# Fewer small VectorE steps in a four-stage attention and FFN pipeline on one core

## The chip, the cores and the metric

The kernel runs on one core of one Trainium2 chip. The metric is the device time in microseconds (us). Three timed runs of the kernel before gave 976.89, 979.91 and 981.96 us, median 979.91 us. TensorE (PE), VectorE (DVE), ScalarE (ACT) and GpSimd (POOL) work side by side, each in its own written order, and meet at semaphores.

## What is computed

The input is x of shape 32 x 256 x 128: 32 sequences of 256 tokens and 128 features. Every sequence passes four blocks, each with a residual and a layer norm ahead of it:

```
x = x + attn_a(layernorm(x))   # 16 heads of 8, window of 32 keys, q and k rms-normed per head
x = x + ffn(layernorm(x))      # fp4_linear gate and up to 352, silu(gate)*up, fp4_linear down to 128
x = x + attn_b(layernorm(x))   # one causal head of 128
x = x + ffn(layernorm(x))

rmsnorm(x, w):      x / sqrt(max(mean(x*x), eps) + eps) * w
attn_b(e):          Q = e @ W_Q; K = e @ W_K; V = e @ W_V
                    softmax(causal(Q @ K.T * 128**-0.5)) @ V
fp4_quant(x):       scale = max|x| over blocks of 16 / 6; round x/scale to the FP4 grid; times scale
```

## The kernel before

**Turns.** A sequence is two tiles of 128 tokens (i = 0, 1). The kernel is a software pipeline written out by hand: turn t works on attention A's first half of sequence t (LAG_A1 = 0), attention A's second half of sequence t-1, the first FFN of sequence t-2 (c = 0), attention B of sequence t-3 and the second FFN of sequence t-4 (c = 1). There is no loop on the chip: `all_turns` writes the instructions of all 39 turns, and on each engine `turn` calls the steps in one fixed order. `T1` and `T2` in it are views of the turn that lie one and two turns back, so a step called with T2 belongs to a pipeline slot that began one turn earlier than a step called with T1. A step is written only if its sequence exists (`on`). Every dependency is a semaphore in `done`, and `T.wait(event, lag, per, at)` waits for the count that it has after `at` of its `per` increments for this sequence. Engines run their instructions strictly in the written order, so a step whose wait is not met holds up all that stands behind it.

**Attention A's maximum.** Scores of a tile lie in two PSUM banks `ps_s[0]` and `ps_s[1]` (b = 0, 1). VectorE's `smax` (line 811) takes the negated maximum of each window from one bank into 8 columns of `mx`; `smax_part1` (line 818) rounds it to bf16 and `smax_part2` (line 822) takes the rest, again in bf16. TensorE's `shift` (lines 1164 to 1170) then adds both parts back into the same bank with two matmuls, after which ScalarE's `exp` (line 532) reads it. Each of these steps exists once per tile and bank.

**Where they stand.** TensorE calls `shift(0, 0)` after `v` and ahead of `h_transpose(c=0, i=1)`, `a_x_transpose` and `down(0, 1)` (lines 1365 to 1369). VectorE calls `smax(0, 0)`, `b_residual`, `a_residual`, `smax_part1(0, 0)`, `f_stats(0)`, `smax_part2(0, 0)`, `smax(0, 1)`, `f_residual(0, 0)`, `h_up(1)`, `smax_part1(0, 1)`, `h_round(1)`, `smax_part2(0, 1)` (lines 1025 to 1037). `h_up` and `h_round` are the two rounding passes of the FFN's hidden layer over 128x704 elements (lines 719 and 722).

**The inverse root.** For the rms norm of q and k, 64 values a partition, VectorE computes x**-0.5 by an integer seed (line 845) and three Newton steps of three instructions each (`newton_a`, `newton_b`, `newton_y`, lines 848 to 861). POOL's `qk_normed` (line 433) waits for the last.

**The rest that is touched.** `stats` (line 689) has bn_stats, a wait, a memset of a 128x1 scratch tile, bn_aggr; `o_guarded` (line 982) has the same memset ahead of copy_predicated. In attention B, `b_max` gives the negated maximum, `b_max_scaled` (line 948) multiplies it by the softmax scale, and `b_exp` (line 624) uses scale and bias.

Of the kernel before, what the change touches and what calls it, by code (L numbers as in the profile page):

```python
# [44 lines left out]
ALU = mybir.AluOpType  # L45
# [49 lines left out]
def build(nc, x_dram, wq, bq, wk, bk, wv, bv, wo, bo, qn_w, kn_w, W_Q, W_K, W_V, w_gate, w_up, w_down, out_dram):  # L95
# [14 lines left out]
    NW = L // QD  # L110
    A_SCALE = float(HD) ** -0.5
    B_SCALE = float(D) ** -0.5
# [6 lines left out]
    with ExitStack() as ctx:  # L119
        def sb(name, shape, dt=F32):  # L120
            return ctx.enter_context(nc.sbuf_tensor(name, shape, dt))
# [4 lines left out]
        def sem(name):  # L126
# [38 lines left out]
        zeros = sb("zeros", [P, L])  # L165
        scratch = sb("scratch", [P, 1])

# [10 lines left out]
        ms, ms_x = sb("ms", [P, NR]), sb("ms_x", [P, NR])  # L178
        rs_y = sb("rs_y", [P, 4, NR])
        rs_a = sb("rs_a", [P, NR])  # L180
        rs_b = sb("rs_b", [P, NR])
        qk_n = sb("qk_n", [P, TILES, 2, D])
        v_win = sb("v_win", [P, V_RING, NW, HP, 2, VW])
# [53 lines left out]
        b_nm = sb("b_nm", [P, TILES])  # L237
        b_bias = sb("b_bias", [P, TILES])
        b_p = sb("b_p", [P, 3 * P])
# [16 lines left out]
            v_ps v_evac qk_t_ps q_t k_st s_half s_ps mx mx1 mx2 s_shift p pt_ps pt pv a2_vec o_t_ps o_t a_out y1  # L256
            b_vec b_aggr b_ve b_rstd b_nb b_xn b_xt_ps b_xt b_tv_ps b_tv b_s_ps b_bias b_p b_pt_ps b_pt b_out y3""".split()
# [4 lines left out]
        A1_STEPS = "stats ms x y0 a0 b0 y1 a1 b1 y2 a2 b2 y3".split()  # L262
        A2_STEPS = "o_rs o_n o_bad o_ok".split()
# [58 lines left out]
        def _(pool):  # L322
# [110 lines left out]
            def qk_normed(T):  # L433

                T.wait(done["a1_vec"], LAG_A1, len(A1_STEPS), A1_STEPS.index("y3") + 1)
                T.wait(done["qk_t_ps"], LAG_A1 + 1)
                pool.tensor_tensor(qk_n[:].rearrange("p i a (h d) -> p (i a h) d", d=HD),
                                   qk_c[:].rearrange("p i a (h d) -> p (i a h) d", d=HD),
                                   rs_y[:, 3].unsqueeze(2).to_broadcast([P, NR, HD]), ALU.mult
                                   ).then_inc(done["qk_n"], 1)  # L440
# [28 lines left out]
        def _(act):  # L469
# [154 lines left out]
            def b_exp(T):  # L624
                T.wait(done["b_bias"], LAG_B)
                T.wait(done["b_pt_ps"], LAG_B + 1)
                T.wait(done["b_vec"], LAG_B + 1, len(B_STEPS))
                for i in range(TILES):
                    act.activation(b_p[:, i * P:i * P + P * (i + 1)], ps_m[:, i * P:i * P + P * (i + 1)], ACT.Exp,
                                   bias=b_bias[:, i:i + 1], scale=B_SCALE, accum_out=b_sum[:, i:i + 1]  # L630
                                   ).then_inc(done["b_p"], 1)
# [56 lines left out]
        def _(dve):  # L688
            def stats(T, s, lag, x, bn, mv, vec, steps, event, per=1):
# [7 lines left out]
                T.wait(done[vec], lag, len(steps), steps.index("stats") + 1)  # L697
                dve.memset(scratch[:], 0.0)
                for i in range(TILES):
# [113 lines left out]

            def smax_part1(T, i, b):

                T.wait(done["s_shift"], LAG_A2 + 1, 2 * TILES, 2 * i + b + 1)
                T.wait(done["mx"], LAG_A2, 2 * TILES, 2 * i + b + 1)
                dve.tensor_copy(mx1[:, i, b * 8:b * 8 + 8], mx[:, i, b * 8:b * 8 + 8]).then_inc(done["mx1"], 1)

            def smax_part2(T, i, b):  # L820
                T.wait(done["mx1"], LAG_A2, 2 * TILES, 2 * i + b + 1)
                dve.tensor_tensor(mx2[:, i, b * 8:b * 8 + 8], mx[:, i, b * 8:b * 8 + 8], mx1[:, i, b * 8:b * 8 + 8],
                                  ALU.subtract).then_inc(done["mx2"], 1)

# [22 lines left out]

            def newton_a(T, j):
# [5 lines left out]
            def newton_b(T, j):  # L854
                a1_step(T, f"a{j}")
                dve.scalar_tensor_tensor(rs_b[:], rs_a[:], -0.5, ms_x[:], ALU.mult, ALU.mult).then_inc(done["a1_vec"], 1)

            def newton_y(T, j):
                a1_step(T, f"b{j}")
                dve.scalar_tensor_tensor(rs_y[:, j + 1], rs_b[:], 1.5, rs_y[:, j], ALU.add, ALU.mult  # L860
                                         ).then_inc(done["a1_vec"], 1)
# [86 lines left out]
            def b_max_scaled(T):  # L948
                T.wait(done["b_vec"], LAG_B, len(B_STEPS), B_STEPS.index("nm") + 1)
                T.wait(done["b_p"], LAG_B + 1, TILES)  # L950
                dve.tensor_scalar(b_bias[:], b_nm[:], B_SCALE, None, ALU.mult).then_inc(done["b_bias"], 1)

# [40 lines left out]
            def turn(T):  # L993
                TE, T1, T2 = T.later(-1), T.later(1), T.later(2)
                if T2.on(LAG_A1): newton_b(T2, 1)
                if T2.on(LAG_F[0]): gate(T2, 0, 1)
                if T2.on(LAG_F[0]): h(T2, 0, 1)
                if T2.on(LAG_A1): newton_y(T2, 1)
                if T2.on(LAG_F[0]): h_max(T2, 0)
                if T2.on(LAG_A1): newton_a(T2, 2)  # L1000
                if T2.on(LAG_F[0]): h_scales(T2, 0)
                if T2.on(LAG_A1): newton_b(T2, 2)
                if T2.on(LAG_F[0]): h_inverse(T2, 0)
                if T2.on(LAG_A1): newton_y(T2, 2)
                if T1.on(LAG_A1): a_stats(T1)
# [69 lines left out]
        def _(pe):  # L1075
# [338 lines left out]
```

## Time and profile before

| quantity | value |
|---|---|
| median of 3 runs | 979.91 us |
| lowest and highest run | 976.89 and 981.96 us |
| profiled execution, its own time | 976.28 us |
| its span, first to last instruction | 974.5 us |
| mean granted TensorE clock | 0.95 |
| instructions | 33128 |

The busy shares are averages over the span. The pipeline fills until about 125 us and drains from about 889 us; between them all four engines repeat one pattern per turn. The rows further below are taken from that stretch, mostly from the turn between 425 and 452 us. All rows come from the one profiled execution. A start time is in us from the span's start, the second number of a timeline row is its length, and square brackets hold the idle time of the engine ahead of it and what released it.

### The profile page before, as it was taken

Reading aid. Unit: us, or ns where it says so; the run is one execution under the profiler, and the core shown is the slowest. Engines: PE = TensorE matmul, PEld = TensorE weight load, DVE = VectorE, ACT = ScalarE, POOL = GpSimd, SP = SyncE. Lnnn points to the kernel's source line nnn. Section 1 sums busy time; section 2 is a strip of 40 time slices with the busy share of each in tenths; the row PEclk is TensorE's granted clock in tenths of the full one; section 3 lists DMA queues with packets and bytes.
Section 4 is the critical chain, followed back from the end, with each engine's and each line's share of the span. In section 5 each row is a group of like instructions: output and inputs, shape, how many; then the busy total and the mean of one; then the engine's idle time right before and its main releaser. Section 6 shows DMA issues by size and latency. Waiting matters only on the chain.

```text
span 974.5 us, 33128 instructions
## 1 busy us (share of the span) xinstructions
PE 850.4 (87%) x12145; PEld 599.5 (62%) x12145; DVE 815.4 (84%) x2875; ACT 666.2 (68%) x1516; POOL 499.2 (51%) x890
## 2 busy tenths in 40 slices
PE   2778999899999999999999999999899999987754
PEld 1445666666666666666666766666666666665542
DVE  6566799898999989998999989999889999988632
ACT  1556577777787777777777777777777777775431
POOL 3233356555555646655555545665555555655321
PEclk9889899999999999999999999999999999999765
DMA  2000000000000000000000000000000000000000
GB/s 79 2 7 2 2 12 13 3 13 13 14 13 13 13 13 12 4 13 13 13 14 12 13 13 13 3 13 13 12 13 14 12 13 13 5 4 7 7 6 11
DMA packets 20386, 11.79 MB, mean 12 GB/s; under 512 B 1600, under 2 KB 20224, under 8 KB 20224
## 3 DMA queue, kind: packets, MB, share of 16 engines
q1 hardware_dynamic: 19648, 9.40, 3.4%
q8 instruction: 98, 1.61, 0.7%
q14 instruction: 64, 0.52, 0.2%
q10 hardware_dynamic: 576, 0.26, 0.1%
HBM read 5.46 MB, written 4.19 MB: 10 GB/s over the span
## 4 chain that ended last, share of the span: by engine, by line
PE 49%; issue 16%; POOL 13%; DVE 8%; ACT 1%; POOLq 0%; DVEq 0%; ACTq 0%
PE ps_m L1077 10%; PE ps_s L1077 7%; PE ps_g L1077 7%; PE ps_u L1077 5%; PE ps_a L1077 4%; PE ps_x L1077 4%; PE ps_pt L1179 4%; POOL f_rstd L387 3%; PE ps_x L1237 3%; PE ps_u L1230 2%; POOL f_nb L389 2%; POOL f_hq L428 2%; POOL f_xq L412 2%; POOL f_xs L403 2%; DVE y_in L962 1%
## 5 line engine op out<-in xcount | busy, mean ns | idle before, releaser
L428 POOL TENSOR_TENSOR f_hq<-f_hr,h_short 128x352 f32<-128x352 f32 x128 | 101.7, 814 | 98.0 <-DVE f_hr L722 98.0
L420 POOL TENSOR_TENSOR f_hs<-f_h,h_inv 128x704 f32<-128x704 f32 x64 | 88.7, 1386 | 118.8 <-DVE h_inv L894 118.8
L1077 PE MATMUL ps_x<-wd_t,f_ht 128*128 128x128 f32 x768 | 120.2, 297 | 6.7 <-ACT f_ht L471 6.3
L1077 PEld LDWEIGHTS ps_x<-wd_t,f_ht 128*128 128x128 f32 x768 | 107.2, 207 | 23.7 <-ACT f_ht L471 17.4
L811 DVE TENSOR_REDUCE mx<-ps_s 128x8 f32<-128x512 f32 x128 | 87.9, 687 | 25.7 <-PE ps_s L1077 24.8
L1077 PE MATMUL ps_g<-wgu_t,f_xt 128*128 128x352 f32 x256 | 100.2, 474 | 1.3 <-DVE f_g L920 0.5
L1077 PE MATMUL ps_u<-wgu_t,f_xt 128*128 128x352 f32 x256 | 99.9, 472 | 0.6 <-issue 0.6
L537 ACT ACTIVATE f_hlift<-f_hs 128x704 bf16<-128x704 f32 x64 | 50.6, 791 | 71.1 <-POOL f_hs L420 71.1
L471 ACT ACTIVATE f_ht<-ps_x 128x384 f32<-128x384 f32 x128 | 62.9, 491 | 46.3 <-PE ps_x L1237 45.5
L1237 PE MATMUL ps_x<-ident,f_hq 128*128 128x128 f32 x384 | 68.5, 290 | 18.5 <-POOL f_hq L428 15.3
L471 ACT ACTIVATE v_win<-ps_m 64x512 f32<-64x512 f32 x64 | 40.5, 632 | 63.8 <-PE ps_m L1077 63.4
L920 DVE SCALAR_TENSOR_TENSOR f_g<-f_tanh,ps_g 128x352 f32<-128x352 f32 x128 | 66.4, 519 | 18.6 <-ACT f_tanh L527 15.6
L1077 PE MATMUL ps_s<-k_st,q_t 32*32 32x256 f32 x2048 | 81.4, 386 | 0.0
L412 POOL TENSOR_TENSOR f_xq<-f_xr,x_short 128x256 f32<-128x256 f32 x64 | 39.7, 621 | 80.6 <-DVE f_xr L722 80.5
L1179 PE MATMUL ps_pt<-ident,probs 128*128 128x128 f32 x512 | 79.0, 277 | 1.7 <-ACT probs_t L471 1.6
L527 ACT ACTIVATE f_tanh<-ps_g 128x352 f32<-128x352 f32 x128 | 59.5, 465 | 29.9 <-PE ps_g L1077 29.8
L471 ACT ACTIVATE probs_t<-ps_pt 128x512 f32<-128x512 f32 x128 | 75.6, 590 | 1.9 <-PE ps_pt L1179 1.7
L1077 PE MATMUL ps_s<-mx,identb 128*128 128x512 bf16 x256 | 76.6, 381 | 0.2
L532 ACT ACTIVATE probs<-ps_s 128x512 f32<-128x512 f32 x128 | 73.9, 594 | 2.1 <-PE ps_s L1077 0.7
L1237 PEld LDWEIGHTS ps_x<-ident,f_hq 128*128 128x128 f32 x384 | 46.3, 147 | 45.0 <-POOL f_hq L428 30.1
L1179 PEld LDWEIGHTS ps_pt<-ident,probs 128*128 128x128 f32 x512 | 56.2, 140 | 27.1 <-issue 13.5
L403 POOL TENSOR_TENSOR f_xs<-f_xn,x_inv 128x256 f32<-128x256 f32 x64 | 40.6, 635 | 62.6 <-DVE x_inv L878 62.5
(173 smaller groups left out, 2270.5 us busy)
## 6 DMA issues: line engine op xcount, KB each, us to landing
x_ln<-in_L_attn_a_x_dram SPq DMA_DIRECT2D x32, 128.0 KB, 2.3
out_dram<-y_out SPq DMA_DIRECT2D x32, 128.0 KB, 1.8
ffn_raw<-in_L_ffn_w_down_dram SPq DMA_DIRECT2D x1, 176.0 KB, 4.4
ffn_raw<-in_L_ffn_w_gate_dram SPq DMA_DIRECT2D x2, 64.0 KB, 4.8
ffn_raw<-in_L_ffn_w_up_dram SPq DMA_DIRECT2D x2, 64.0 KB, 4.4
w_raw<-in_L_attn_a_wq_w_dram ACTq DMA_DIRECT2D x1, 64.0 KB, 2.2
w_raw<-in_L_attn_a_wk_w_dram ACTq DMA_DIRECT2D x1, 64.0 KB, 2.9
bias<-in_L_attn_a_wq_b_dram SPq DMA_DIRECT2D x1, 64.0 KB, 3.7
```

The costliest lines, as they stand in the source:

```text
L403: pool.tensor_tensor(f_xs[:, c].rearrange("p i (b k) -> p (i b) k", k=FP4_BLOCK), f_xn[:, c].rearrange("p i (b k) -> p (i b) k", k=FP4_BLOCK),
L412: pool.tensor_tensor(f_xq[:, c].rearrange("p i (b k) -> p (i b) k", k=FP4_BLOCK), f_xr[:, c].rearrange("p (b k) -> p b k", k=FP4_BLOCK), x ...
L420: pool.tensor_tensor(f_hs[:, c].rearrange("p (b k) -> p b k", k=FP4_BLOCK), f_h[:, c].rearrange("p i (b k) -> p (i b) k", k=FP4_BLOCK), h_ ...
L428: pool.tensor_tensor(f_hq[:, c, i, 0:FF].rearrange("p (b k) -> p b k", k=FP4_BLOCK), f_hr[:, c, i * FF:i * FF + FF].rearrange("p (b k) -> ...
L471: return act.activation(out, in_, ACT.Copy)
L527: act.activation(f_tanh[:, c, i], ps_g[:, 0:FF], ACT.Tanh).then_inc(done[f"f_tanh_{c}"], 1)
L532: act.activation(probs[:, i, b], ps_s[b][:], ACT.Exp).then_inc(done["p"], 1)
L811: dve.tensor_reduce(mx[:, i, b * 8:b * 8 + 8], ps_s[b][:].rearrange("p (a c) -> p a c", c=WIN), AX, ALU.max, negate=True).then_inc(done["m ...
L920: dve.scalar_tensor_tensor(f_g[:, c, i], f_tanh[:, c, i], 1.0, ps_g[:, 0:FF], ALU.add, ALU.mult).then_inc(done[f"f_g_{c}"], 1)
L1077: return pe.matmul(out, lhsT, rhs, start=start, stop=stop, skip_group_check=True)
L1179: z = pe.transpose(ps_pt[:, a * P:a * P + P], probs[:, i, r, a * P:a * P + P], ident[:])
L1237: z = pe.transpose(ps_x[:, k * P:k * P + P], f_hq[:, c, i, k * P:k * P + P], ident[:])
```

## The change

Five edits; the order of all other steps stays as it was on every engine.

1. `smax_part1` and `smax_part2` run once per tile, over both banks' 16 columns. The calls that stood right after a bank 0 maximum are gone; the calls that remain stand where those of bank 1 stood. Both `shift` of a tile wait for this one `mx2`.
2. The memsets of the scratch tile are gone.
3. The inverse root has one step with a cubic correction (4 instructions: `root_a`, `root_b`, `root_c`, `root_y`) and one Newton step (3), in place of three Newton steps. Its constant factor is taken into A_SCALE and into the last step's constants.
4. Attention B's scale goes into the evacuation of its weight product, once per launch; `b_max_scaled` is gone, `b_max` takes over its wait for `b_p` of the sequence before, and `b_exp` waits for `b_max` directly.
5. `newton_a(2)`, `newton_b(2)`, `newton_y(2)` are gone from the turn; `root_c(0)` follows `root_b(0)` directly.

```diff
-            def smax_part1(T, i, b):
-                T.wait(done["s_shift"], LAG_A2 + 1, 2 * TILES, 2 * i + b + 1)
-                T.wait(done["mx"], LAG_A2, 2 * TILES, 2 * i + b + 1)
-                dve.tensor_copy(mx1[:, i, b * 8:b * 8 + 8], mx[:, i, b * 8:b * 8 + 8]).then_inc(done["mx1"], 1)
-            def smax_part2(T, i, b):
-                T.wait(done["mx1"], LAG_A2, 2 * TILES, 2 * i + b + 1)
-                dve.tensor_tensor(mx2[:, i, b * 8:b * 8 + 8], mx[:, i, b * 8:b * 8 + 8], mx1[:, i, b * 8:b * 8 + 8],
-                                  ALU.subtract).then_inc(done["mx2"], 1)
+            def smax_part1(T, i):
+                T.wait(done["s_shift"], LAG_A2 + 1, 2 * TILES, 2 * i + 2)
+                T.wait(done["mx"], LAG_A2, 2 * TILES, 2 * i + 2)
+                dve.tensor_copy(mx1[:, i], mx[:, i]).then_inc(done["mx1"], 1)
+            def smax_part2(T, i):
+                T.wait(done["mx1"], LAG_A2, TILES, i + 1)
+                dve.tensor_tensor(mx2[:, i], mx[:, i], mx1[:, i], ALU.subtract).then_inc(done["mx2"], 1)
...
             def shift(T, i, b):
-                T.wait(done["mx2"], LAG_A2, 2 * TILES, 2 * i + b + 1)
+                T.wait(done["mx2"], LAG_A2, TILES, i + 1)
...
                 if T2.on(LAG_A2): a_residual(T2)
-                if T1.on(LAG_A2): smax_part1(T1, 0, 0)
                 if T1.on(LAG_F[0]): f_stats(T1, 0)
-                if T1.on(LAG_A2): smax_part2(T1, 0, 0)
                 if T1.on(LAG_A2): smax(T1, 0, 1)
                 if T2.on(LAG_F[0]): f_residual(T2, 0, 0)
                 if T2.on(LAG_F[1]): h_up(T2, 1)
-                if T1.on(LAG_A2): smax_part1(T1, 0, 1)
+                if T1.on(LAG_A2): smax_part1(T1, 0)
                 if T1.on(LAG_A1): weight_scales(T1)
                 if T2.on(LAG_F[1]): h_round(T2, 1)
-                if T1.on(LAG_A2): smax_part2(T1, 0, 1)
+                if T1.on(LAG_A2): smax_part2(T1, 0)
...
-                dve.memset(scratch[:], 0.0)
...
-                if T2.on(LAG_A1): newton_a(T2, 2)
...
-                if T2.on(LAG_A1): newton_b(T2, 2)
...
-                if T2.on(LAG_A1): newton_y(T2, 2)
...
+            def root_c(T):
+                a1_step(T, "b0")
+                dve.scalar_tensor_tensor(rs_c[:], rs_b[:], -10.0 / 3.0, rs_b[:], ALU.add, ALU.mult
+                                         ).then_inc(done["a1_vec"], 1)
...
-                copy(wqk_b[:], ps_x[:, 2 * D:3 * D]).then_inc(bw_evac, 1)
+                act.activation(wqk_b[:], ps_x[:, 2 * D:3 * D], ACT.Copy, scale=B_SCALE).then_inc(bw_evac, 1)
...
-                T.wait(done["b_bias"], LAG_B)
+                T.wait(done["b_vec"], LAG_B, len(B_STEPS), B_STEPS.index("nm") + 1)
...
-                                   bias=b_bias[:, i:i + 1], scale=B_SCALE, accum_out=b_sum[:, i:i + 1]
+                                   bias=b_nm[:, i:i + 1], accum_out=b_sum[:, i:i + 1]
```

For tile 1 the change is the same: the calls at lines 1052 and 1055 go, those at lines 1059 and 1061 stay, all of them ahead of `gate(0, 0)`.

## Rows read from the trace of the kernel before

**Rows 1.** The page, part 1: busy time and share of each engine.
```profile
PE 850.4 (87%) x12145; PEld 599.5 (62%) x12145; DVE 815.4 (84%) x2875; ACT 666.2 (68%) x1516; POOL 499.2 (51%) x890
```
**Rows 2.** Windows: length, then busy us of PE, PEld, DVE, ACT, POOL; granted clock, DMA.
```profile
425.39:452.29 26.90, 25.13 (x379) 17.93 (x380) 24.76 (x90) 20.61 (x49) 15.52 (x28) 1.00 0.04 12
452.29:480.81 28.52, 26.80 (x379) 19.55 (x379) 24.63 (x90) 20.69 (x49) 15.23 (x28) 0.94 0.04 11
454.57:457.98 3.41, 3.41 (x17) 3.35 (x17) 2.13 (x7) 0.79 (x1) 1.14 (x1) 0.50 0.02 5
...
232.00:240.00 8.00, 7.06 (x79) 5.15 (x80) 6.25 (x22) 4.65 (x11) 3.04 (x3) 0.79 0.01 3
560.00:568.00 8.00, 7.06 (x90) 5.34 (x90) 6.30 (x21) 4.32 (x11) 3.39 (x6) 0.79 0.01 2
```
**Rows 3.** Timeline of TensorE: its waits elsewhere in the turn.
```profile
425.39 0.44 PE L1322 MATMUL ps_a<-ident,o_n 128*128 128x128 f32 x2 [0.94 <-DVE o_n L985]
444.25 0.41 PE L1230 MATMUL ps_u<-ident,f_xq 128*128 128x128 f32 x2 [0.16 <-issue]
```
**Rows 4.** The chain that ended last, one piece: start, us, what.
```profile
424.90 0.45 DVE o_n L985
```
**Rows 5.** Timeline of all engines from 430.2 to 433.7 us, TensorE and ScalarE.
```profile
430.93 0.60 PE L1077 MATMUL ps_s<-mx,identb 128*128 128x512 bf16 x2
431.37 0.49 PE L1237 MATMUL ps_x<-ident,f_hq 128*128 128x128 f32 x3
432.35 0.49 ACT L471 ACTIVATE f_ht<-ps_x 128x384 f32<-128x384 f32 x1
432.47 0.41 PE L1250 MATMUL ps_m<-ident,a_xn 128*128 128x128 f32 x2 [0.60 <-ACT v_win L471]
432.73 0.87 ACT L560 ACTIVATE f_xn<-y_in,f_nb,f_rstd 128x128 f32<-128x128 f32 x2
432.89 0.94 PE L1077 MATMUL ps_x<-wd_t,f_ht 128*128 128x128 f32 x6
```
**Rows 6.** Timeline of VectorE from 429 to 433 us.
```profile
429.44 0.16 DVE L818 CAST mx<-mx 128x8 bf16<-128x8 f32 x1
429.55 0.49 DVE L695 BATCH_NORM_STATS2 f_bn<-y_in 128x6 f32<-128x128 f32 x2
...
430.11 0.06 DVE L698 MEMSET scratch<- 128x1 f32 x1
...
430.24 0.13 DVE L822 TENSOR_TENSOR mx<-mx 128x8 bf16<-128x8 f32 x1
430.29 0.68 DVE L811 TENSOR_REDUCE mx<-ps_s 128x8 f32<-128x512 f32 x1
...
431.09 0.88 DVE L719 SCALAR_TENSOR_TENSOR f_hu<-f_hlift,f_hs 128x704 f32<-128x704 bf16 x1
431.89 0.17 DVE L818 CAST mx<-mx 128x8 bf16<-128x8 f32 x1
432.01 0.89 DVE L722 SCALAR_TENSOR_TENSOR f_hr<-f_hlift,f_hu 128x704 f32<-128x704 bf16 x1
432.82 0.16 DVE L822 TENSOR_TENSOR mx<-mx 128x8 bf16<-128x8 f32 x1
```
**Rows 7.** Timeline of TensorE: bank 0's shift in turns 6 and 33.
```profile
130.81 0.60 PE L1077 MATMUL ps_s<-mx,identb 128*128 128x512 bf16 x2
867.91 0.60 PE L1077 MATMUL ps_s<-mx,identb 128*128 128x512 bf16 x2
```
**Rows 8.** Timeline: bank 1's second part of tile 1 on VectorE, then TensorE's shift.
```profile
440.67 0.16 DVE L822 TENSOR_TENSOR mx<-mx 128x8 bf16<-128x8 f32 x1
...
441.19 0.59 PE L1077 MATMUL ps_s<-mx,identb 128*128 128x512 bf16 x2
```
**Rows 9.** Groups by line on VectorE: count, busy us, mean ns.
```profile
L856 DVE SCALAR_TENSOR_TENSOR rs_b<-rs_a,ms_x 128x64 f32<-128x64 f32 x96 | 21.3, 222 | 0.2
L951 DVE TENSOR_SCALAR b_bias<-b_nm 128x2 f32<-128x2 f32 x32 | 5.2, 164 | 0.0
```

More of the change, by code:

```diff
@@ L32 @@
 RSQRT_SEED = 0x5F3759DF
+ROOT_LIFT = 8.0 / 3.0
 FP4_BLOCK = 16
@@ L110, in build @@
     NW = L // QD
-    A_SCALE = float(HD) ** -0.5
+    A_SCALE = float(HD) ** -0.5 / ROOT_LIFT ** 2
     B_SCALE = float(D) ** -0.5
@@ L165, in build @@
         zeros = sb("zeros", [P, L])
-        scratch = sb("scratch", [P, 1])
         x_ln = sb("x_ln", [P, X_RING, TILES, D])
@@ L178, in build @@
         ms, ms_x = sb("ms", [P, NR]), sb("ms_x", [P, NR])
-        rs_y = sb("rs_y", [P, 4, NR])
+        rs_y = sb("rs_y", [P, 3, NR])
         rs_a = sb("rs_a", [P, NR])
         rs_b = sb("rs_b", [P, NR])
+        rs_c = sb("rs_c", [P, NR])
         qk_n = sb("qk_n", [P, TILES, 2, D])
@@ L237, in build @@
         b_nm = sb("b_nm", [P, TILES])
-        b_bias = sb("b_bias", [P, TILES])
         b_p = sb("b_p", [P, 3 * P])
@@ L256, in build @@
             v_ps v_evac qk_t_ps q_t k_st s_half s_ps mx mx1 mx2 s_shift p pt_ps pt pv a2_vec o_t_ps o_t a_out y1
-            b_vec b_aggr b_ve b_rstd b_nb b_xn b_xt_ps b_xt b_tv_ps b_tv b_s_ps b_bias b_p b_pt_ps b_pt b_out y3""".split()
+            b_vec b_aggr b_ve b_rstd b_nb b_xn b_xt_ps b_xt b_tv_ps b_tv b_s_ps b_p b_pt_ps b_pt b_out y3""".split()
         for c in range(2):
@@ L260, in build @@
                 h_inv f_hs f_hlift f_hr f_hq f_gate f_up f_tanh f_g f_h f_ht_ps f_ht f_down y_out""".split()]
-        A1_STEPS = "stats ms x y0 a0 b0 y1 a1 b1 y2 a2 b2 y3".split()
+        A1_STEPS = "stats ms x y0 a0 b0 c0 y1 a1 b1 y2".split()
         A2_STEPS = "o_rs o_n o_bad o_ok".split()
@@ L433, in qk_normed @@
             def qk_normed(T):
-                T.wait(done["a1_vec"], LAG_A1, len(A1_STEPS), A1_STEPS.index("y3") + 1)
+                T.wait(done["a1_vec"], LAG_A1, len(A1_STEPS), A1_STEPS.index("y2") + 1)
                 T.wait(done["qk_t_ps"], LAG_A1 + 1)
@@ L438, in qk_normed @@
                                    qk_c[:].rearrange("p i a (h d) -> p (i a h) d", d=HD),
-                                   rs_y[:, 3].unsqueeze(2).to_broadcast([P, NR, HD]), ALU.mult
+                                   rs_y[:, 2].unsqueeze(2).to_broadcast([P, NR, HD]), ALU.mult
                                    ).then_inc(done["qk_n"], 1)
@@ L846, in seed, with root_a @@
                                   ).then_inc(done["a1_vec"], 1)
-            def newton_a(T, j):
+            def root_a(T, j):
                 a1_step(T, f"y{j}")
@@ L852, in newton_a, with root_b, root_y @@
                 dve.tensor_tensor(rs_a[:], rs_y[:, j], rs_y[:, j], ALU.mult).then_inc(done["a1_vec"], 1)
-            def newton_b(T, j):
+            def root_b(T, j):
                 a1_step(T, f"a{j}")
[L856 to L860, printed above, removed]
+                dve.scalar_tensor_tensor(rs_b[:], rs_a[:], (1.0, -0.5 / ROOT_LIFT ** 2)[j], ms_x[:], ALU.mult, ALU.mult
+                                         ).then_inc(done["a1_vec"], 1)
+            def root_c(T):
+                a1_step(T, "b0")
+                dve.scalar_tensor_tensor(rs_c[:], rs_b[:], -10.0 / 3.0, rs_b[:], ALU.add, ALU.mult
+                                         ).then_inc(done["a1_vec"], 1)
+            def root_y(T, j):
+                a1_step(T, ("c0", "b1")[j])
+                dve.scalar_tensor_tensor(rs_y[:, j + 1], (rs_c, rs_b)[j][:], (5.0, 1.5)[j], rs_y[:, j], ALU.add, ALU.mult
                                          ).then_inc(done["a1_vec"], 1)
@@ L943, in b_max @@
                 T.wait(done["b_s_ps"], LAG_B)
+                T.wait(done["b_p"], LAG_B + 1, TILES)
                 for i in range(TILES):
@@ L946, in b_max @@
                 z.then_inc(done["b_vec"], 1)
[L948 to L951, printed above, removed]
             def b_sums(T):
@@ L983, in o_guarded @@
                 a2_step(T, "o_bad")
-                dve.memset(scratch[:], 0.0)
                 dve.copy_predicated(o_n[:].rearrange("p a d -> p (a d)"), o_bad[:], zeros[:]).then_inc(done["a2_vec"], 1)
@@ L994, in turn @@
                 TE, T1, T2 = T.later(-1), T.later(1), T.later(2)
-                if T2.on(LAG_A1): newton_b(T2, 1)
+                if T2.on(LAG_A1): root_b(T2, 1)
                 if T2.on(LAG_F[0]): gate(T2, 0, 1)
                 if T2.on(LAG_F[0]): h(T2, 0, 1)
-                if T2.on(LAG_A1): newton_y(T2, 1)
+                if T2.on(LAG_A1): root_y(T2, 1)
                 if T2.on(LAG_F[0]): h_max(T2, 0)
-                if T2.on(LAG_A1): newton_a(T2, 2)
                 if T2.on(LAG_F[0]): h_scales(T2, 0)
-                if T2.on(LAG_A1): newton_b(T2, 2)
                 if T2.on(LAG_F[0]): h_inverse(T2, 0)
-                if T2.on(LAG_A1): newton_y(T2, 2)
                 if T1.on(LAG_A1): a_stats(T1)
@@ L1009, in turn @@
                 if T2.on(LAG_F[0]): h_up(T2, 0)
-                if T2.on(LAG_B): b_max_scaled(T2)
                 if T2.on(LAG_F[1]): gate(T2, 1, 1)
@@ L1051, in turn @@
                 if T1.on(LAG_F[1]): x_max(T1, 1)
-                if T1.on(LAG_A2): smax_part1(T1, 1, 0)
                 if T1.on(LAG_A1): ms_eps(T1)
                 if T1.on(LAG_F[1]): x_scales(T1, 1)
-                if T1.on(LAG_A2): smax_part2(T1, 1, 0)
                 if T1.on(LAG_A2): smax(T1, 1, 1)
@@ L1058, in turn @@
                 if T1.on(LAG_F[1]): x_inverse(T1, 1)
-                if T1.on(LAG_A2): smax_part1(T1, 1, 1)
-                if T1.on(LAG_A1): newton_a(T1, 0)
-                if T1.on(LAG_A2): smax_part2(T1, 1, 1)
+                if T1.on(LAG_A2): smax_part1(T1, 1)
+                if T1.on(LAG_A1): root_a(T1, 0)
+                if T1.on(LAG_A2): smax_part2(T1, 1)
                 if T1.on(LAG_F[0]): gate(T1, 0, 0)
                 if T2.on(LAG_F[1]): f_residual(T2, 1, 1)
-                if T1.on(LAG_A1): newton_b(T1, 0)
+                if T1.on(LAG_A1): root_b(T1, 0)
+                if T1.on(LAG_A1): root_c(T1)
                 if T1.on(LAG_F[0]): h(T1, 0, 0)
-                if T1.on(LAG_A1): newton_y(T1, 0)
+                if T1.on(LAG_A1): root_y(T1, 0)
                 if T1.on(LAG_F[1]): x_up(T1, 1)
-                if T1.on(LAG_A1): newton_a(T1, 1)
+                if T1.on(LAG_A1): root_a(T1, 1)
                 if T1.on(LAG_F[1]): x_round(T1, 1)
```

## Prediction, written before the changed kernel was run

> **What bounds the kernel now.** I read the busy shares first [rows 1]: TensorE (PE) 87%, VectorE (DVE) 84%. Neither is full, so the turn has to be read. The windows come next [rows 2]: a turn of 26.90 us holds 25.13 us of PE work and 24.76 us of DVE records. Those DVE records overlap: a 128x8 cast that lasts 0.16 us is followed by the next start after 0.11 us [rows 6]. PE's work does not fold like that and leaves 1.77 us. The PE timeline names nearly all of it: 0.94 us ahead of `o_transpose`, where PE waits for DVE's `o_n` [rows 3], 0.60 us ahead of `a_x_transpose`, where it waits for ScalarE's `v_win` [rows 5], and 0.16 us ahead of `x_transpose(1)` [rows 3]. So PE paces most of the turn in its own order, and DVE decides at a few points. What matters of this change is whether it moves one of those points. It makes one.
>
> A second thing is in the windows [rows 2]. The turn after 452.29 lasts 28.52 us, 1.62 us more, with the same instructions; its mean granted clock is 0.94, and the stretch from 454.57 has 0.50, that is 1.2 GHz instead of 2.4. PE is busy for all 3.41 us of it. Ahead of it lay the 0.94 us wait for `o_n`. There are four such falls while the pipeline is full (the first and the last stretch of 8 us that show them stand in rows 2), though the 0.94 us wait comes every turn.
>
> **The change, part by part.**
>
> *One split for both banks, tile 0: the term that decides.* Before, `shift(0, 0)` on PE needs only bank 0's `mx2`, which DVE issues at 430.24, 0.13 us long, so ready at 430.37; PE reaches the shift at 430.93 [rows 5, 6], 0.56 us of slack. After, it needs the one `mx2` of the tile, and that call stands where bank 1's stood: behind `smax(0, 1)`, `f_residual(0, 0)`, `h_up(1)`, part 1 and `h_round(1)`. In the trace that place is 432.82 plus 0.16, ready at 432.98 [rows 6]. Ahead of it three things are gone: bank 0's part 1 (429.44 to 429.55, 0.11 us), bank 0's part 2 (430.24 to 430.29, 0.05 us), and the memset in `f_stats` (0.06 us long; 0 to 0.06 us of path, as the wait for bn_stats stays; I take 0.04). That is 0.20 us, so `mx2` is ready at 432.78. From DVE's end to PE's start is 0.04 us, as at `o_n` (424.90 + 0.45, PE at 425.39) [rows 4, 3]. PE starts the shift at 432.82, not 430.93: a wait of 1.89 us.
>
> What stands behind it on PE: `h_transpose(0, 1)`, `a_x_transpose`, `down(0, 1)`, `shift(0, 1)`, `qk`, everything. Some is covered. Before, `h_transpose` ran 431.37 to 431.86, but its evacuation on ScalarE started only at 432.35 behind `v_win`, and `down` at 432.89 [rows 5]. After, ScalarE is free: the shift takes 0.44 us to the next start, transposes 0.49, hand-over 0.04, evacuation 0.49, hand-over 0.05, so `down` starts at 432.82 + 1.51 = 434.33, 1.44 us later. The 0.60 us wait for `v_win` is gone, and about 0.4 us between `a_x_transpose` and `down` takes its place. ScalarE's `f_xn` stands right behind that evacuation (432.73 before) and moves by 1.43 us too; DVE's `x_max` waits for it, then POOL and the second half of the turn. So PE, ScalarE and DVE are late by the same 1.44 us, and from here PE has only 0.16 us of waits until the `o_n` wait. That wait is a chain PE, DVE, PE, and moves along whole. The next turn starts 1.44 us late.
>
> *Tile 1.* The split now comes after both maxima, but ahead of `gate(0, 0)`; in the trace bank 1's `mx2` is ready at 440.67 + 0.16 = 440.83 and PE starts `shift(1, 0)` at 441.19 [rows 8], 0.36 us of slack, and DVE is no later relative to PE. 0 us; at worst 0.1.
>
> *Memsets, 5 a turn.* Each 0.06 us [rows 6]. The one in `o_guarded` lies on the `o_n` path: I take 0.03 us off (0 to 0.06). The others lie ahead of POOL's roots or beside PE work.
>
> *Root and attention B's scale.* Each turn issues two 128x64 steps less (of nine, seven are left), 0.22 us long [rows 9], and one step of 0.16 us in attention B [rows 9]. While PE sets the pace they buy time only where DVE is late for PE: at most the 0.16 us before `x_transpose(1)`; bounds 0 and 0.16, I take 0.09, and 0.05 for the two memsets on the way to `x_transpose(0)` (0 to 0.12). `qk_normed` on POOL comes earlier, but PE's use of it is a turn's length away. In the fill, where the chain runs alone, two steps of 0.22 us plus hand-over: 0.5 us once. The scale in the weights is one instruction of the same size.
>
> *Sum.* Per turn 1.44 - 0.03 - 0.09 - 0.05 = 1.27 us (bounds 1.1 to 1.5). It applies where `h_up(1)` and `h_round(1)` stand between: turns 6 to 33, 28 turns, shifts from 130.81 to 867.91 [rows 7]. In the four turns ahead of them those two are missing and the wait is small: 0. 28 x 1.27 = 35.6, less 0.5: 35.1 us.
>
> *The clock.* A full turn now holds 1.89 us of wait after `v`, 0.4 us soon after, and 0.94 us before `o_n`. The trace shows falls in 4 of 28 turns with the 0.94 us wait, none prices the longer one. Bounds: 4 falls as now (0 us), or one every turn, 24 more x 1.62 = 38.9 us. I take one turn in two, 14 falls: 10 x 1.62 = 16.2 us, because the new wait is twice the one that goes with falls now.
>
> The profiled execution took 976.3 us (span 974.5), so 976.3 + 35.1 + 16.2 = 1027.6. The median of the runs shown is 3.6 us above that execution; I put the same on top: 1031 us.
>
> **Rivals.**
>
> *R1, the wait without more falls.* For: falls now come in only one turn of seven. Against: the new wait is twice as long. 976.3 + 35.1 + 3.6 = 1015 us.
>
> *R2, a fall every turn.* 976.3 + 35.1 + 38.9 + 3.6 = 1054 us. For: after the wait come transposes, another 0.4 us of wait, and later the `o_n` wait. Against: the four turns between two falls. The Trainium skill, TensorE: Matmul & The Clock Gate, HAM oscillation, describes a kernel whose matmuls are repeatedly cut by waits and where the clock drops back each time round; by that rule R2 is what happens. The trace agrees that waits and falls go together, but not that each wait brings one.
>
> *R3, DVE sets the pace, faster.* The place is DVE's own order: if DVE were behind everywhere, PE's waits would be its shadow and the new wait would be taken up by them. The thirteen instructions gone and one added per turn sum to 5 x 0.06 + 4 x 0.16 + 2 x 0.22 + 0.16 = 1.5 us of records [rows 6, 9]; by their steps, 0.05 to 0.13 us each, about 1.0. 32 x 1.0 to 1.5 gives 32 to 48 us off, 932 to 948 us. It decides only if PE's 1.89 us are covered, and PE has 0.60 of cover there. A partial form: all of 0.60 + 0.94 + 0.16 covers it and DVE gains 0.5 us a turn net: 979.9 - 28 x 0.5 = 966. For: DVE at 84% [rows 1]. Against: DVE itself waits for PE and ScalarE in the turn, and the 0.94 us chain starts from PE. The Trainium skill, VectorE: DVE Perf Modes, TRN2 errata, says that each SBUF-source operation pays a fixed latency that many small operations pay each time; by it the small steps are worth their full records, the upper figure. The trace has 0.05 to 0.12 us from their start to the next.
>
> *R4, the wait is covered and nothing moves.* If `shift(0, 0)` had slack on PE: 980 us. It has none in the written order.
>
> **How the numbers follow.** Forecast (10 to 19 falls) 55%, R1 with few falls 22%, R2 15%, R3 5%, R4 3%. The forecast's own range is 1024 to 1046. The range of 8 in 10 leaves out R3 and R4 and the top of R2: with 1.1 us a turn and no more falls, 976.3 + 30.3 + 3.6 = 1010 at the low end; 1.5 us a turn (41.5) and 20 more falls (32) give 1053 at the high end. A change within 0.5% is about what a measurement of this kernel can't tell from none. From these cases: faster 0.05, same 0.03, slower 0.92.
>
> **What would show it.** Right: a PE wait of about 1.9 us at bank 0's shift, released by the DVE instruction of `smax_part2`; the `v_win` wait ahead of `a_x_transpose` gone; `f_xn` on ScalarE about 1.4 us later against `v`; turns near 28.2 us at full clock and near 29.8 with a fall; `o_n` wait still near 0.9. The clock step: count the turns with a stretch at 0.50. It would be wrong if PE reached the shift later than DVE's split, if turns stayed below 27.5 us at full clock, or if the wait were there and the next turn's start did not move.

## The result and the profile after

The changed kernel takes 1047.15 us (median of 4 runs, 1042.84 to 1051.95); the kernel before takes 978.4 us in the same comparison. The ratio is 1.0704 with a 95% interval of 1.0639 to 1.0769: slower by 68.8 us. The prediction had 1031 us with a range of 1010 to 1053 us; the sign came out and the time lies in the range, but the time was put 16 us too low, and it lies 1 us above the narrower 1024 to 1046 us that the prediction gives for its own case.

The page of the changed kernel, part 1 (busy time and share of each engine):
```profile
PE 877.4 (84%) x12145; PEld 621.5 (59%) x12145; DVE 804.5 (77%) x2491; ACT 665.4 (64%) x1516; POOL 489.1 (47%) x890
```
Against [rows 1], VectorE (DVE) has 384 instructions and 10.9 us of busy time less, and the span is 72.5 us longer. TensorE (PE) has the same 12145 matmuls and is 27 us busier: the same work at a lower clock. The list of waits of the changed kernel (in total, times, longest) has a new entry among PE's. In the kernel before, PE has no long wait for this tile:
```profile
PE ps_s L1071 <- DVE mx L823: 54.0, 31, 2.0
```
The timeline of all engines around it (start, length, idle before and its releaser), to be read beside [rows 5] and [rows 6]:
```profile
489.53 0.17 DVE L819 CAST mx<-mx 128x16 bf16<-128x16 f32 x1
489.65 0.89 DVE L723 SCALAR_TENSOR_TENSOR f_hr<-f_hlift,f_hu 128x704 f32<-128x704 bf16 x1
490.46 0.17 DVE L823 TENSOR_TENSOR mx<-mx 128x16 bf16<-128x16 f32 x1
...
490.69 0.60 PE L1071 MATMUL ps_s<-mx,identb 128*128 128x512 bf16 x2 [1.97 <-DVE mx L823]
491.13 0.49 PE L1231 MATMUL ps_x<-ident,f_hq 128*128 128x128 f32 x3
491.46 0.38 PE L1244 MATMUL ps_m<-ident,a_xn 128*128 128x128 f32 x2
491.66 0.49 ACT L473 ACTIVATE f_ht<-ps_x 128x384 f32<-128x384 f32 x1 [1.62 <-PE ps_x L1231]
...
492.20 0.94 PE L1071 MATMUL ps_x<-wd_t,f_ht 128*128 128x128 f32 x6 [0.36 <-ACT f_ht L473]
...
492.94 0.42 DVE L872 TENSOR_REDUCE x_amax<-f_xn 128x16 f32<-128x256 f32 x1 [2.31 <-ACT f_xn L562]
```
PE stands 1.97 us at bank 0's shift and is released by the second part of the split, which sits behind the 0.89 us of `h_round`. The 0.60 us wait for `v_win` ahead of `a_x_transpose` is gone, a wait of 0.36 us for `f_ht` has come, and DVE's `x_max` waits 2.31 us for `f_xn`. Counted from `o_transpose`, which I use as the mark of a turn, `down(0, 1)` starts at 7.50 us before (432.89 - 425.39, [rows 5, 3]) and at 9.08 us after (492.20 - 483.12).

Windows of the changed kernel, a turn without a clock fall, a turn with one, and inside a fall (columns as in [rows 2]):
```profile
483.12:511.73 28.61, 25.13 (x380) 18.06 (x380) 24.34 (x78) 20.63 (x49) 15.09 (x28) 1.00 0.04 11
452.82:483.12 30.30, 26.82 (x380) 19.13 (x380) 24.55 (x78) 20.60 (x49) 15.09 (x28) 0.94 0.04 11
462.32:465.73 3.41, 3.41 (x12) 2.44 (x11) 2.23 (x12) 1.65 (x4) 1.80 (x5) 0.50 0.00 0
```
A turn at full clock has grown from 26.90 to 28.61 us at the same 25.13 us of PE work, a turn with a fall from 28.52 to 30.30. In the record of the granted clock of the profiled execution, 20 stretches at 0.50 ("falls") begin in the 28 full turns, each in another turn, against 4 before. Fourteen of them begin 0.5 to 1.9 us after the end of the new wait. The other six begin 2.3 to 2.5 us after the start of `o_transpose`, so behind the 0.92 us wait for `o_n`; the four of the kernel before all begin 2.3 us after it.

A fall does not cost the same everywhere. One turn with a fall behind the wait for `o_n`, and its shift:
```profile
541.75:571.34 29.59, 26.73 (x379) 19.50 (x379) 24.40 (x78) 20.64 (x49) 15.08 (x28) 0.94 0.04 11
550.30 0.60 PE L1071 MATMUL ps_s<-mx,identb 128*128 128x512 bf16 x2 [1.36 <-DVE mx L823]
```
This turn is 0.98 us longer than one at full clock, where the turn from 452.82 is 1.69 us longer. PE loses time at the low clock (26.73 us busy against 25.13), VectorE does not (24.40 against 24.34), so the new wait is 1.36 us in place of 1.97 and takes up part of the loss. Five of the six turns of this kind are 0.9 to 1.2 us longer.

**Where the 72.5 us of span are.** The 28 full turns, from the `o_transpose` of turn 6 to the last one, take 833.3 us, against 763.8 us before: 69.5 us. The longer turn at full clock makes 28 x 1.71 us = 47.9 of it. The 21.6 us left stand beside 16 more falls: 1.35 us for each, if nothing else differs. The last 3.0 us lie ahead of the full turns (1.3) and behind them (1.7).

One more thing in that turn had not been foreseen. VectorE and PE, timeline of the changed kernel:
```profile
500.57 0.22 DVE L856 SCALAR_TENSOR_TENSOR rs_b<-rs_a,ms_x 128x64 f32<-128x64 f32 x1
...
500.82 0.22 DVE L861 SCALAR_TENSOR_TENSOR rs_c<-rs_b 128x64 f32<-128x64 f32 x1
...
500.97 0.51 DVE L934 TENSOR_TENSOR f_h<-f_g,ps_u 128x352 f32<-128x352 f32 x1
...
501.63 0.83 PE L1071 MATMUL ps_u<-wgu_t,f_xt 128*128 128x352 f32 x2
```
`rs_c` needs `rs_b` right ahead of it and starts 0.25 us behind it; `f_h` comes 0.40 us after `rs_b`'s start. In the kernel before it comes 0.13 us after (441.38 and 441.51). That `f_h` frees the bank that PE's next up product writes. Measured from `o_transpose`, PE is 1.47 us late ahead of this product and 1.69 us late at its start.

### The profile page after: what moved, and what is told of

Same layout as the page of the kernel before. It is cut to its first block, busy times and chain, and to the rows that moved or that the text cites. A ratio compares the mean times of both kernels' runs of the same rounds, so it can differ in the third digit from the quotient of the medians.

```text
span 1047.0 us, 32682 instructions
## 1 busy us (share of the span) xinstructions
PE 877.4 (84%) x12145; PEld 621.5 (59%) x12145; DVE 804.5 (77%) x2491; ACT 665.4 (64%) x1516; POOL 489.1 (47%) x890
## 4 chain that ended last, share of the span: by engine, by line
PE 57%; DVE 14%; issue 13%; POOL 3%; ACT 2%; POOLq 0%; DVEq 0%; ACTq 0%
PE ps_s L1071 12%; PE ps_m L1071 11%; PE ps_x L1071 7%; PE ps_g L1071 6%; PE ps_u L1071 5%; PE ps_pt L1173 5%; PE ps_a L1071 4%; PE ps_x L1231 4%; DVE f_hr L723 3%; PE ps_u L1224 2%; DVE mx L812 1%; ACT f_ht L473 1%; DVE f_bn L697 1%; DVE y_in L964 1%; DVE o_n L986 1%
## 5 line engine op out<-in xcount | busy, mean ns | idle before, releaser
L1071 PE MATMUL ps_x<-wd_t,f_ht 128*128 128x128 f32 x768 | 130.1, 314 | 15.1 <-ACT f_ht L473 15.1
L1071 PEld LDWEIGHTS ps_x<-wd_t,f_ht 128*128 128x128 f32 x768 | 115.7, 222 | 32.3 <-ACT f_ht L473 26.0
L1071 PE MATMUL ps_s<-mx,identb 128*128 128x512 bf16 x256 | 83.3, 409 | 54.2 <-DVE mx L823 54.0
L872 DVE TENSOR_REDUCE x_amax<-f_xn 128x16 f32<-128x256 f32 x64 | 26.5, 415 | 74.4 <-ACT f_xn L562 74.4
```

The lines of the kernel that those rows point to most:

```text
L1071: return pe.matmul(out, lhsT, rhs, start=start, stop=stop, skip_group_check=True)
```

## Experiments

Theory A: the loss is the place of the joint split in VectorE's order, with the clock falls that PE's new wait brings, plus a small term of the new root. Theory B: the loss comes from another edit or from joining as such. Theory C: having fewer small steps gains time, and something hides it. Ratios are to the kernel before. Turn lengths and counts of falls are from the one profiled execution of each kernel; where a comparison rests on a few falls, it is weak. "Full turns together" is the time from the `o_transpose` of turn 6 to the last one.

### The joint split alone

```diff
 kernel before, with only:
+            def smax_part1(T, i): ...   # both banks' 16 columns
+            def smax_part2(T, i): ...
-                T.wait(done["mx2"], LAG_A2, 2 * TILES, 2 * i + b + 1)
+                T.wait(done["mx2"], LAG_A2, TILES, i + 1)
```


> The kernel before with the joint split alone. Theory A (the place of the split pays nearly all): PE waits about 2.0 us ahead of bank 0's shift, a full turn at full clock is about 28.5 us, near 19 clock falls, time ratio 1.065 to 1.075. Theory B (the loss comes from the other edits, or from all together): ratio under 1.03.

Measured: 1036.99 us, ratio 1.0616 (1.0573 to 1.0659). A turn at full clock by windows, and PE's timeline in the next one:
```profile
508.25:536.60 28.35, 24.93 (x379) 18.00 (x380) 24.33 (x86) 20.57 (x49) 15.16 (x28) 1.00 0.04 12
```
```profile
536.60 0.44 PE L1317 MATMUL ps_a<-ident,o_n 128*128 128x128 f32 x2 [0.94 <-DVE o_n L984]
544.17 0.60 PE L1072 MATMUL ps_s<-mx,identb 128*128 128x512 bf16 x2 [1.97 <-DVE mx L822]
```
The same wait, 16 falls in the full turns where about 19 were expected, 12 of them 0.8 to 2.0 us behind the new wait and 4 behind the wait for `o_n`. The turn is 28.35 us: 1.45 us over the kernel before. The ratio is a little under the 1.065 expected, with fewer falls and a turn 0.15 us shorter than expected. Theory B as stated (under 1.03) is out. The shift starts 7.57 us after `o_transpose` here, with the memset in `f_stats` still there, and 7.57 us in the changed kernel without it: that memset was worth nothing on this path.

### All but the joint split

```diff
 changed kernel, with smax_part1, smax_part2 and shift's wait per bank as in the kernel before
```


> The changed kernel with the split back per bank, all other edits kept. Theory A: no PE wait ahead of bank 0's shift; the one term left against the change is root_c ahead of h(0, 0), 0.25 us a turn, against 0.1 us gained by the memsets: full turn 27.0 to 27.1 us, about 4 falls, ratio 1.00 to 1.01. Theory B (the other edits cost much): over 1.03. Theory C (they gain, DVE sets the pace): under 0.99.

Measured: 977.57 us, ratio 1.0003 (0.9976 to 1.0030). PE's timeline:
```profile
460.17 0.61 PE L1074 MATMUL ps_s<-mx,identb 128*128 128x512 bf16 x2
461.71 0.41 PE L1247 MATMUL ps_m<-ident,a_xn 128*128 128x128 f32 x2 [0.60 <-ACT v_win L471]
```
No wait at the shift, the `v_win` wait is back. From `o_transpose` to `o_transpose` most turns take 27.12 us, 0.22 us more than before, yet the time is the same: only one fall lies in the full turns where the kernel before had four (28 x 0.22 = 6.2 us lost, 3 x 1.62 = 4.9 us gained; the full turns together take 765.4 us against 763.8). The other edits together, eight VectorE instructions less per turn, bring no gain that can be measured. Theory C is out.

### The new root alone

```diff
 kernel before, with the four-step cubic and one Newton step; root_c(T1) right behind root_b(T1, 0)
```


> The kernel before with the new inverse root alone. Theory A: root_c waits for root_b right behind it and holds h(0, 0), whose bank PE's next up product needs; 0.25 us a turn, full turn 27.1 to 27.2 us, ratio 1.005 to 1.01 by 28 x 0.25 = 7 us. Theory C (two steps less on VectorE are a gain): ratio 0.995 or less.

Measured: 977.44 us, ratio 1.0019 (0.9992 to 1.0046). By windows, one turn:
```profile
427.19:454.34 27.15, 25.33 (x380) 18.00 (x380) 24.75 (x88) 20.76 (x49) 15.46 (x28) 1.00 0.04 12
```
The turn has grown by 0.25 us as theory A says; the time has not grown by the 0.5 to 1% expected, as two falls are left of four. The turn length is the sharper instrument here: how many turns see a fall differs between kernels with the same waits, and one fall weighs as much as six turns' 0.25 us. The run with all edits but the joint split has a turn of 27.12 us, 0.03 us less than here, and that prices the memsets and attention B's scale together.

### Filling PE's wait

```diff
 changed kernel; in PE's order, for full turns:
+                if T1.on(LAG_A2): filler(T1)      # 8 x matmul(ps_pt, identb, bias_rows), 512 columns, not read
                 if T1.on(LAG_A2): shift(T1, 0, 0)
```


> The changed kernel with 8 matmuls of 512 bf16 columns (0.22 us each, 1.75 us) put on PE between v and bank 0's shift, into a bank that nobody reads then. They lie in the wait of 1.97 us. Theory A (clock falls follow PE's waits): the full turn stays at 28.6 us at full clock, falls drop from 19 to 6 or less, time down by 13 to 15 x 1.62 = 21 to 24 us, about 1023 us, ratio 1.045. Theory D (falls come with the pattern of work, not with the wait): falls stay near 19, ratio 1.07.

Measured: 1020.75 us, ratio 1.0431 (1.0382 to 1.0480), 26.4 us under the changed kernel. PE's timeline and the windows of a turn:
```profile
450.27 1.67 PE L1069 MATMUL ps_pt<-bias_rows,identb 128*128 128x512 bf16 x7 [0.16 <-issue]
452.08 0.60 PE L1069 MATMUL ps_s<-mx,identb 128*128 128x512 bf16 x2
```
```profile
444.51:473.11 28.60, 26.82 (x387) 18.78 (x388) 24.33 (x78) 20.62 (x49) 15.08 (x28) 1.00 0.04 11
```
The turn stays at 28.60 us and 3 falls are left of 20, all three behind the wait for `o_n`. The full turns together take 809.4 us against 833.3: 23.9 us for 17 falls, 1.4 us for each. So the two parts of the loss separate: about 24 us hang on PE standing still, the rest on the late split. The mean granted clock of the executions says the same without a count of falls: 0.928 to 0.938 in the changed kernel, 0.958 to 0.964 with the fill. More work on PE made the kernel faster.

### The joint split earlier

```diff
 changed kernel, with:
                 if T1.on(LAG_A2): smax(T1, 0, 1)
+                if T1.on(LAG_A2): smax_part1(T1, 0)
+                if T1.on(LAG_A2): smax_part2(T1, 0)
                 if T2.on(LAG_F[0]): f_residual(T2, 0, 0)
                 if T2.on(LAG_F[1]): h_up(T2, 1)
```


> The changed kernel with both joint steps of tile 0 moved to right behind smax(0, 1), ahead of f_residual(0, 0) and h_up(1). Theory A (the place pays, not the joining): mx2 is ready some 0.3 us after PE reaches bank 0's shift, which the 0.60 us wait for v_win still covers; full turn 27.1 us as with the split per bank, ratio 1.00. Theory B (one mx2 for two shifts costs by itself): over 1.02.

Measured: 981.33 us, ratio 1.0053 (1.0030 to 1.0075). PE's timeline:
```profile
456.70 0.44 PE L1314 MATMUL ps_a<-ident,o_n 128*128 128x128 f32 x2 [0.93 <-DVE o_n L984]
462.75 0.60 PE L1069 MATMUL ps_s<-mx,identb 128*128 128x512 bf16 x2 [0.44 <-DVE mx L821]
```
The wait is 0.44 us instead of 1.97 and the `v_win` wait covers it; most turns take 27.09 us, some 27.44. Place, not joining, makes the loss: 66 us of it go with two calls moved ahead of `f_residual(0, 0)`, `h_up(1)` and `h_round(1)`. Half a per cent is left; the 1.00 expected lies just outside the interval. Why some turns take 27.44 us is open.

### root_c behind h(0, 0)

```diff
 kernel with the earlier split, and in a second run the kernel before with the new root alone:
-                if T1.on(LAG_A1): root_c(T1)
                 if T1.on(LAG_F[0]): h(T1, 0, 0)
+                if T1.on(LAG_A1): root_c(T1)
```


> The run before this one in the list with root_c moved behind h(0, 0). Theory A: the 0.22 to 0.25 us a turn of root_c goes, full turn 26.9 us or a little less, ratio 0.99 to 1.00. Rival: the 0.25 us comes from another step of the root, full turn stays 27.1 us.

> The kernel before with the new inverse root alone and root_c behind h(0, 0). Theory A: full turn 26.9 us, 0.25 less than with root_c ahead of h(0, 0); ratio 0.995 to 1.00. Rival: 27.15 us stays.

Measured: 983.24 us, ratio 1.0066 (1.0039 to 1.0093) on top of the earlier split; 979.33 us, ratio 1.0012 (0.9989 to 1.0034) with the root alone. The turns are 27.09 or 27.45 us in the first and 27.16 us in the second: not shorter at all. PE's timeline of the second:
```profile
446.44 0.41 PE L1236 MATMUL ps_u<-ident,f_xq 128*128 128x128 f32 x2 [0.42 <-issue]
```
The up product is no longer late, but `x_transpose(1)` now waits 0.42 us where it waited 0.16 [rows 3]. It needs the bank that VectorE's `h(0, 1)` frees, and `h(0, 1)` stands behind `root_c` in either place. Theory A was right on the 0.25 us and wrong on what it hangs on. It expected ratios of 0.99 to 1.00 and 0.995 to 1.00: the first was missed, the second lies at its upper end within the noise.

### Four steps in the stretch

```diff
 kernel before with the new root alone (root_c ahead of h(0, 0)), with:
-                if T2.on(LAG_A1): root_b(T2, 1)
                 if T2.on(LAG_F[0]): gate(T2, 0, 1)
                 if T2.on(LAG_F[0]): h(T2, 0, 1)
-                if T2.on(LAG_A1): root_y(T2, 1)
+                if T2.on(LAG_A1): root_b(T2, 1)
                 if T2.on(LAG_F[0]): h_max(T2, 0)
+                if T2.on(LAG_A1): root_y(T2, 1)
```


> The kernel before with the new inverse root alone, root_b(1) moved behind h(0, 1) and root_y(1) behind h_max(0). Moving root_c behind h(0, 0) had only moved the delay to x_transpose(1). Theory A (VectorE's stretch from gate(0, 0) to h(0, 1) is on the path, and the new root has five steps in it where the old had four): with four in it the full turn is back at 26.9 us. Rival (root_c's own wait for root_b is what costs, whatever stands behind): 27.1 us stays.

Measured: 974.89 us, ratio 0.9991 (0.9970 to 1.0012). By windows, one turn:
```profile
478.35:505.36 27.01, 25.34 (x379) 17.99 (x379) 24.66 (x88) 20.72 (x49) 15.44 (x28) 1.00 0.05 12
```
0.14 of the 0.25 us come back by taking one step out of the stretch between `gate(0, 0)` and `h(0, 1)`. The remaining 0.11 us fit `root_c`'s start 0.25 us behind `root_b`, against 0.13 to 0.14 us for a step whose input is older, but no run separates that. So neither statement held whole: a step in the stretch costs its 0.13 us, and most likely a direct dependence adds the rest.

### The shift later on PE

```diff
 changed kernel, PE's order:
-                if T1.on(LAG_A2): shift(T1, 0, 0)
                 if T2.on(LAG_F[0]): h_transpose(T2, 0, 1)
                 if T1.on(LAG_A1): a_x_transpose(T1)
                 if T2.on(LAG_F[0]): down(T2, 0, 1)
+                if T1.on(LAG_A2): shift(T1, 0, 0)
```


> The changed kernel with bank 0's shift moved on PE behind down(0, 1); VectorE's order as in the changed kernel. Theory A: the split is ready at 7.50 us after o_transpose and PE reaches the shift at about 8.3, so the wait of 1.97 us is gone and the v_win wait of 0.6 us is back; full turn 27.1 us (root_c's 0.25 stays), ratio 1.00 to 1.01. Rival (the joint split costs wherever the shift stands, because exp comes later): full turn over 27.5 us.

Measured: 993.71 us, ratio 1.0159 (1.0116 to 1.0202). PE's timeline:
```profile
468.05 0.41 PE L1242 MATMUL ps_m<-ident,a_xn 128*128 128x128 f32 x2 [0.71 <-ACT v_win L471]
468.47 0.94 PE L1069 MATMUL ps_x<-wd_t,f_ht 128*128 128x128 f32 x6
469.24 1.03 PE L1069 MATMUL ps_s<-mx,identb 128*128 128x512 bf16 x4
```
The wait is gone, and turns take 27.44 us: more than the 27.1 expected, less than the rival's 27.5. The ratio lies above the 1.00 to 1.01 expected. Both shifts now stand behind `down` (x4), and the 0.44 us of bank 0's shift, which before lay beside the wait for `v_win`, are now on PE's path: everything behind is 0.42 us late. Measured from `o_transpose`, 0.11 us come back before `x_transpose(0)` and root_c takes 0.25: 0.42 - 0.11 + 0.25 = 0.56, as the turn shows (27.44 - 26.90 = 0.54). So moving the shift has a price of its own, but not the rival's: PE has no idle time ahead of `probs_transpose`, which reads what `exp` makes.

### Filling the wait for o_n

```diff
 three kernels, PE's order:
+                if T2.on(LAG_A2): filler(T2, 4)   # 4 x matmul(ps_pt, identb, bias_rows), 512 columns, not read
                 if T2.on(LAG_A2): o_transpose(T2)
```


> The run before this one in the list with 4 matmuls of 512 bf16 columns (0.88 us) on PE ahead of o_transpose, in the 0.93 us wait for o_n, into a bank that nobody reads then. If the remaining falls follow that wait, none is left in the full turns and about 4 x 1.6 = 6 us go: ratio 0.985 to 0.99 with turns at 26.9 us. If the fill delays o_transpose, turns grow instead.

> Candidate: split per bank as before, memsets gone, scale in the weights, new root with the same move as in the run ahead, and 4 matmuls of 512 bf16 columns on PE in the 0.93 us wait ahead of o_transpose. Full turn 26.8 to 26.9 us and no clock fall in it: 4 x 1.6 us and up to 28 x 0.1 us less than before, 967 to 972 us, ratio 0.99. Rival (falls or other delays come back elsewhere): ratio 1.00.

> The kernel before with the same 4 matmuls ahead of o_transpose and nothing else. If the clock falls of the full turns follow the wait for o_n: 0 falls, turn 26.9 us, 4 x 1.6 = 6.5 us less, ratio 0.993. If not: 4 falls stay, ratio 1.00.

| kernel with the fill | us | ratio (95%) | falls in full turns |
|---|---|---|---|
| early split, root_c late | 976.75 | 0.9997 (0.9977 to 1.0017) | 0 |
| all edits but the joint split, root moved | 966.28 | 0.9901 (0.9875 to 0.9927) | 0 |
| kernel before | 964.35 | 0.9879 (0.9850 to 0.9908) | 0 |

Kernel before with the fill, PE's timeline, and the windows of a turn:
```profile
445.67 0.81 PE L1077 MATMUL ps_pt<-bias_rows,identb 128*128 128x512 bf16 x3
446.32 0.38 PE L1326 MATMUL ps_a<-ident,o_n 128*128 128x128 f32 x2
```
```profile
419.44:446.32 26.88, 25.18 (x372) 18.01 (x358) 24.74 (x90) 19.66 (x46) 15.51 (x28) 1.00 0.04 12
```
The turn is as long as before and no fall is left in the full turns of any of the three. The gain on the kernel before is 12 us by the medians, where 6.5 us were expected. Its full turns together take 7.0 us less, and 3.7 us are saved ahead of them (121.61 against 125.27 us), where the mean granted clock is 0.93 against 0.89. This is the fastest of all kernels run, and it has none of the change's edits. With all edits but the joint split it is 966.28 us: no better. With the early split, the matmuls take 6.5 us off as expected (983.24 to 976.75), but the ratio of 0.985 to 0.99 was missed, as its turns stay at 27.09 or 27.44 us where 26.9 was expected.

## Why the prediction came out as it did

**The step that decides, and its size.** A wait at bank 0's shift, released by `smax_part2`: it was put at 1.89 us; the profile lists 1.97 us, and the shift starts 2.03 us later than before (7.57 against 5.54 us after `o_transpose`). The split was to be 0.20 us earlier than in the trace; it starts 0.09 us earlier (7.34 against 7.43 us after `o_transpose`), and PE followed its end after 0.06 instead of 0.04 us. The memset's 0.04 us were 0, shown by the run with the joint split alone; the two removed small steps gave less than their start-to-start times. `down` came 1.58 us late for 1.44. The cover, 0.45 us by `v_win`'s wait, came out: 2.03 - 1.58 = 0.45. Tile 1's term of 0 held as well: `shift(1, 0)` is no later than the matmuls ahead of it.

**Root and memsets: wrong sign.** This is the step that failed. The prediction took it as -0.09, -0.05 and -0.03 us a turn, with 0 as the worst case for the root. Measured +0.25 for the root (28.61 against 28.35 us; 27.15 against 26.90 us) and 0.01 or less for the guard's memset. I had counted the steps of a turn, two fewer, and not where they stand: the three that went lay late, where VectorE is ahead of PE, and the one that came lies between `gate(0, 0)` and `h(0, 1)`, where PE waits for two banks in turn. The bound was drawn on one side only. 0.34 us a turn, 9.5 us in all.

**A gain that was guessed for the wrong reason.** Before `x_transpose(0)` 0.11 us came back, against 0.05 put down to memsets. The joint split alone, memsets kept, has it too: its `down(0, 1)` is 1.58 us late and its turn only 1.45 us longer. So the 0.05 was near by luck. The traces of both kernels show what PE follows here, which the prediction left out of its list of PE's waits; first the kernel before, then the changed one:
```profile
437.61 0.62 POOL L412 TENSOR_TENSOR f_xq<-f_xr,x_short 128x256 f32<-128x256 f32 x1 [0.48 <-DVE f_xr L722]
438.29 0.20 PEld L1230 LDWEIGHTS ps_u<-ident,f_xq 128*128 128x128 f32 x2 [0.53 <-POOL f_xq L412]
...
496.81 0.62 POOL L414 TENSOR_TENSOR f_xq<-f_xr,x_short 128x256 f32<-128x256 f32 x1 [0.92 <-DVE f_xr L723]
497.49 0.20 PEld L1224 LDWEIGHTS ps_u<-ident,f_xq 128*128 128x128 f32 x2 [0.41 <-POOL f_xq L414]
```
`x_transpose(0)` starts 0.06 us behind the end of POOL's `f_xq` in both, and `f_xq` is only 1.47 us late. The chain to it gained the rest on VectorE: `x_up` starts 0.16 us after its input is ready in the kernel before, behind `qk_clip` (436.66 against 436.50), and 0.03 us after it in the changed one (495.84 against 495.81). This is read from the traces; no run tests it.

**The clock.** 20 falls came for 14, just above the 10 to 19 that the forecast allowed, and the time beside them is 21.6 us for 16.2: 5.4 us low. The price of a fall was a little too high (1.35 us for 1.62, as the new wait takes up part of some), the number too low. That PE's wait brings them is shown by the fill; how many come could only be bracketed. The Trainium skill, TensorE: Matmul & The Clock Gate, HAM oscillation, describes a kernel that stands still in each round for a DMA transfer, and whose clock drops back each time round; its waits are longer than the 1.97 us here. The prediction read that as a fall every turn (R2). The measurement decides otherwise: 8 of the 28 turns ran without a fall, and 20 is nearer to the 14 taken than to 28. The fourteen falls close behind the new wait and the six behind the wait for `o_n` show that either wait can bring one. The falls of the kernel before come every fourth turn between 236 and 564 us, with three turns between two of them and not four as the prediction has it; what picks the turn is not shown.

**The sum.** Predicted 35.1 + 16.2 = 51.3 us, span difference 72.5. Turn length 28 x (1.71 - 1.27) = 12.3, falls 5.4, the 3.0 us outside the full turns and the 0.5 us that the fill was to gain make the 21.2 us between. Of the 12.3, the root's term alone makes 9.5.

**Rivals.** R3 (VectorE sets the pace): out, eight instructions less per turn gave 1.0003. The Trainium skill, VectorE: DVE Perf Modes, TRN2 errata, has many small operations each pay a fixed latency. The trace agrees where a step needs the one right ahead of it: 0.25 us to the next start. As a price for an independent one the measurement decides otherwise: 0.05 to 0.13 us, and less when it is taken out. R4 (no wait) is out. R1 and R2 bracket the result: 16 more falls lie between 0 and 24.

## What to carry to other kernels

Joining two small steps delays the first of them to where the second stood, so ask what is written between the two and which in-order engine waits for the first; here the split itself came 0.09 us earlier, and its first user waited 1.97 us. A new step costs by the stretch in which it lies, and an instruction count over the turn does not tell its sign. Where an engine's clock falls after its waits, the wait can have a second price, here 21.6 us beside 47.9, and matmuls whose result nobody reads, put into the wait, can be worth more than the tuning around it.

## What the runs showed of the hardware

TensorE's granted clock fell from 1.00 to 0.50 (2.4 to 1.2 GHz) behind waits of 0.94 us (4 times in 28 turns) and of 1.97 us (14 times in 28). A fall cost 1.62 us in the kernel before, and 0.98 to 1.69 us in the turns shown of the changed one, the less where a wait for another engine came behind it. Matmuls whose result nobody reads, 1.75 us or 0.88 us of them a turn in those waits, took 20 falls to 3 and 4 to 0 without moving the turn length, and moved the time by 26 and 12 us; of the 12 us, 3.7 us lie ahead of the full turns. I had not expected that the kernel before could be beaten by 1.2% by adding work to its busiest engine.
